# An attention and expert block on one core: late expert weights one to a unit, expert activations in another buffer, the last projection in two halves

### What is the reference?

```python
xn = layernorm(x)                     # x: 32 x 256 x 128, float32 (8192 tokens)
q  = xn @ Wq.T                        # 8 heads of 32
kv = xn @ Wkv_down.T                  # latent of 64
k, v = kv @ Wk_up.T, kv @ Wv_up.T
a  = softmax(q k^T / sqrt(32)) v @ Wo.T
e  = floor(x . wr + br) mod 8         # the expert of each token, 8 experts, F = 512
f  = relu(x @ W1[e] + b1[e]) @ W2[e] + b2[e]
return x + a(xn) + f(xn)              # both branches read the normalised x
```

### Which lines change?

- Late weights: one expert a unit in units 9 to 12 on ScalarE and VectorE (before: two each around units 10 and 12), with their loads from unit 8 and their stores from unit 10 to 13. The expert table `texp` is computed in units 7 and 8 in place of 13.
- The weights of the first seven tiles are loaded in unit 14; the first token groups ahead of the other transfers of unit 15.
- `hh` and `hl` lie in `padd`, the pair sums' buffer, and VectorE's two waits for `stk` transfers are gone.
- The last 12 transposed score tiles use four PSUM banks in place of two, so TensorE may run four ahead of the exponential.
- The last block's expert rows are added before its projection; normalisation, projection, addition and store go in two halves.

```diff
+    LATE = 9
-        hh = split[:, 0, :, :]
-        hl = split[:, 1, :, :]
+        hh, hl = (padd_f[:, 1024 * i:1024 * (i + 1)].bitcast(F16).rearrange("p (a n) -> p a n", a=4) for i in range(2))
...
+        def four_banks(u, n):
+            return isinstance(u, int) and 8 * u + n >= 8 * NU - 12
+
+        def st_bank(u, n):
+            return n % 4 if four_banks(u, n) else 2 + n % 2
...
             def early_weights(u):
-                if u == 9:
+                if u == LATE - 1:
                     for par in range(2):
                         sp.wait_ge(pool_scat[par], 128 * 2)
                     load_late(EARLY)
                     load_late(EARLY + 1)
-                if u == 11:
-                    store_late(EARLY)
-                    store_late(EARLY + 1)
-                    load_late(EARLY + 2)
-                    load_late(EARLY + 3)
-                    load_w2(0)
-                    load_w2(1)
-                if u == 12:
-                    load_w2(2)
-                    load_w2(3)
-                if u == 13:
-                    store_late(EARLY + 2)
-                    store_late(EARLY + 3)
+                for e in range(EARLY, E):
+                    if u == LATE + 1 + e - EARLY:
+                        store_late(e)
+                        if e + 2 < E:
+                            load_late(e + 2)
+                if u in (11, 12, 14):
+                    first = {11: 0, 12: 2, 14: 4}[u]
+                    load_w2(first)
+                    load_w2(first + 1)
                 if u == 14:
-                    load_w2(4)
-                    load_w2(5)
+                    first_weights()
+                if u == 15:
+                    load_w2(E - 2)
+                    load_w2(E - 1)
...
                     if half == 0 and u == NU // 2 - 1:
-                        first_tiles()
+                        for par in range(2):
+                            sp.wait_ge(pool_scat[par], 128 * 4)
+                        load_group(0)
+                        load_group(1)
...
-            for s in (NSB - 2, NSB - 1):
-                store_out(s, s * 4, s * SB)
-            sp.wait_ge(sp_out, 16 * NSB)
+            store_out(NSB - 2, NC - 8, NTOK - 2 * SB)
+            for bb in range(2):
+                sp.wait_ge(dve_out, NSB + bb)
+                first = NC - 4 + 2 * bb
+                sp.dma_start(rows_of(out_rows, first, 2), acc_of(first, 2)).then_inc(sp_out, 16)
+            sp.wait_ge(sp_out, 16 * (NSB + 1))
...  scalar engine
-                    late = {10: EARLY, 12: EARLY + 2}.get(u) if isinstance(u, int) else None
+                    late = isinstance(u, int) and LATE <= u < LATE + E - EARLY
...
-                    if late is not None:
-                        late_weights(late)
+                    if late:
+                        late_weights(EARLY + u - LATE)
...
-                    if late is not None:
-                        late_weights(late + 1)
...  vector engine
+            def last_experts():
+
+                dve.wait_ge(pool_g[1], (NSB - 2) * 32 + 64)
+                a4 = acc[:, NC - 4:NC, :]
+                V.scalar_tensor_tensor(a4, yg[:, 1, :, :], 1.0 / (WS * WS), a4, ALU.mult, ALU.add
+                                       ).then_inc(dve_part, 1)
+
+            def last_half(bb):
+                dve.wait_ge(dve_part, 1)
+                dve.wait_ge(pe_wo, NSB + bb)
+                a2 = acc[:, NC - 4 + 2 * bb:NC - 2 + 2 * bb, :]
+                V.tensor_tensor(a2, bank[7 - bb][:, 0:256].rearrange("p (c d) -> p c d", c=2), a2,
+                                ALU.add).then_inc(dve_out, 1)
...
-                            if u in (10, 12) and n == 7:
-                                late_low(EARLY + u - 10)
-                            if u in (11, 13) and n == 2:
-                                late_low(EARLY + u - 10)
-                            if u == 13 and n in (4, 6):
-                                tile_experts(n // 2 - 2)
+                            if LATE <= u < LATE + E - EARLY and n == 6:
+                                late_low(EARLY + u - LATE)
+                            if u in (7, 8) and n == 6:
+                                tile_experts(u - 7)
...
             finish_unit(NU // 2 - 1)
-            dve.wait_ge(sp_stk[1], 96 * (NIT // 2 + 1))
-            dve.wait_ge(sp_stk[2], 96 * (NIT // 2 + 1))
...
             expert_sum(NSB - 2, 0)
-            finish_unit(NU - 1)
-            residual(NSB - 1)
-            expert_sum(NSB - 1, 1)
+            normalise(2 * NU - 2, 0, 3, NSB - 1)
+            last_experts()
+            normalise(2 * NU - 1, 1, 3, NSB - 1)
+            for bb in range(2):
+                last_half(bb)
...  tensor engine, scores_T
-                if not (isinstance(u, int) and 8 * u + n < 2):
+                if four_banks(u, n) and 8 * u + n < 8 * NU - 10:
+                    pe.wait_ge(dve_max, 8 * NU)
+                elif four_banks(u, n):
+                    pe.wait_ge(act_exp, 8 * u + n - 3)
+                elif not (isinstance(u, int) and 8 * u + n < 2):
                     pe.wait_ge(act_exp, 8 * u + n - 1)
+                b = st_bank(u, n)
...
+            def last_proj(bb):
+
+                pe.wait_ge(dve_acc, NSB - 1)
+                pe.wait_ge(dve_on, 4 * NSB - 1 + bb)
+                for tc in (2 * bb, 2 * bb + 1):
+                    t = slice(tc * P, (tc + 1) * P)
+                    for g in range(NG):
+                        ins = mm(bank[7 - bb][:, tc % 2 * P:(tc % 2 + 1) * P], oT[:, 1, g, t], wo_s[:, g, :],
+                                 start=(g == 0), stop=(g == NG - 1))
+                ins.then_inc(pe_wo, 1)
...
-            out_proj(NSB - 1, 1, NU)
+            for bb in range(2):
+                last_proj(bb)
```

More of the change, by code:

```diff
@@ L235, in attention_moe_block @@
         dve_out = sem("dve_out")
+        dve_part = sem("dve_part")
         sp_out = sem("sp_out")
@@ L393, in load_w1, with first_weights @@
                 sp.dma_start(w1_f[:, t % NB, :], wsplit[bass.ds(e, 1), :, 0:W1E // 2].squeeze(0)).then_inc(sp_w1[t % NB], 16)
-            def first_tiles():
+            def first_weights():
                 sp.wait_ge(dve_rt, 3)
@@ L402, in first_tiles @@
                     load_w1(t, ex[t])
[L403 to L408, removed]
             def experts():
@@ L650, in exp @@
                     act.wait_ge(pe_pv, 2 * (u - 1) + bb + 1)
-                nc.scalar.activation(prob[:, bb, h, :, :].rearrange("p a c -> p (a c)"), bank[2 + n % 2],
+                nc.scalar.activation(prob[:, bb, h, :, :].rearrange("p a c -> p (a c)"), bank[st_bank(u, n)],
                                      ACT.Exp, scale=SCALE).then_inc(act_exp, 1)
@@ L1184, in scores_T @@
                     pe.wait_ge(sp_mrow, u * 16 + 16)
-                if not (isinstance(u, int) and 8 * u + n < 2):
+                if four_banks(u, n) and 8 * u + n < 8 * NU - 10:
[3 more added lines that the diff above has]
+                elif not (isinstance(u, int) and 8 * u + n < 2):
                     pe.wait_ge(act_exp, 8 * u + n - 1)
+                b = st_bank(u, n)
                 for kc in range(2):
                     t0 = bb * T
-                    ins = mm(bank[2 + n % 2][:, kc * T:(kc + 1) * T],
+                    ins = mm(bank[b][:, kc * T:(kc + 1) * T],
                              stk[0:97, k % 4, 0, h, t0 + kc * P:t0 + (kc + 1) * P],
```

### What does the profiler show before the change?

How to read it: one execution, slowest core, us unless ns; L and a number is a source line. 1 busy time by engine, 2 the same in 40 slices (tenths; PEclk the granted TensorE clock), 3 DMA queues, 4 the chain that set the end, 5 groups by cost and what they waited for, 6 DMA issues and landing times.

```text
span 542.4 us, 15156 instructions
## 1 busy us (share of the span) xinstructions
PE 467.0 (86%) x5014; PEld 325.9 (60%) x5014; DVE 418.7 (77%) x908; ACT 351.8 (65%) x872; POOL 373.3 (69%) x366
## 2 busy tenths in 40 slices
PE   2566277998999978898899999998899999999975
PEld 1245234564665654556799999995656656665624
DVE  5985188867778797886688888886798898898834
ACT  2678135657667767576577777775587677686643
POOL 4438212587888896962677777775988888898840
PEclk9995568899999999899899999999999999999969
DMA  7896621344554849559588888863466456677121
GB/s 225 282 232 265 168 67 51 83 94 101 117 107 106 203 98 290 166 147 271 159 258 260 263 260 253 260 196 93 99 133 136 124 134 139 123 142 140 51 78 40
DMA packets 82954, 87.00 MB, mean 160 GB/s; under 512 B 10608, under 2 KB 66384, under 8 KB 82896
## 3 DMA queue, kind: packets, MB, share of 16 engines
q1 hardware_dynamic: 78800, 77.86, 53.1%
q0 software_dynamic: 4096, 8.40, 6.3%
HBM read 38.87 MB, written 22.04 MB: 112 GB/s over the span
## 4 chain that ended last, share of the span: by engine, by line
PE 46%; issue 15%; POOL 13%; DVE 10%; ACT 5%; DMA 5%; SPq 2%; another core or an unknown queue 1%; POOLq 1%; ACTq 0%; DVEq 0%
POOL split L529 12%; PE psum L1205 10%; PE psum L1175 9%; PE psum L1189 8%; PE psum L1236 5%; PE psum L1220 5%; DVE negm L929 3%; PE psum L1123 3%; PE psum L1125 3%; PE psum L1124 3%; DMA stk<-mT 3%; DVE split L841 2%; DMA acc<-x 2%; SPq L311 2%; ACT prob L651 1%
## 5 line engine op out<-in xcount | busy, mean ns | idle before, releaser
L651 ACT ACTIVATE prob<-psum 128x512 f32<-128x512 f32 x256 | 150.1, 592 | 116.5 <-PE psum L1189 97.5
L929 DVE TENSOR_REDUCE negm<-psum 128x2 f16<-128x512 f32 x256 | 170.6, 684 | 64.2 <-PE psum L1175 45.8
L576 POOL TENSOR_TENSOR padd<-prob 128x512 f32<-128x512 f32 x104 | 125.9, 1210 | 61.2 <-ACT prob L651 58.2
L1189 PE MATMUL psum<-stk 97*128 97x256 f16 x512 | 101.1, 281 | 19.8 <-DMA stk<-mT 10.4
L1175 PE MATMUL psum<-stk 96*128 96x256 f16 x512 | 102.4, 284 | 11.9 <-DVE negm L929 10.8
L529 POOL TENSOR_TENSOR split<-xTl,split 128x512 f16<-128x512 f32 x72 | 83.5, 1159 | 36.2 <-DVE split L1030 36.2
L721 ACT ACTIVATE xTl<-psum,xn_all 128x128 f32<-128x128 f32 x288 | 82.2, 369 | 29.8 <-POOL split L529 21.5
L545 POOL DMA_INDIRECT xsort<-xn_all,pos x64 | 67.8, 1060 | 14.4 <-issue 13.2
L1175 PEld LDWEIGHTS psum<-stk 96*128 96x128 f16 x512 | 43.6, 100 | 53.0 <-DVE negm L929 23.5
L553 POOL DMA_INDIRECT xn_all<-ysort,pos x64 | 65.7, 1026 | 13.9 <-issue 8.1
L1205 PE MATMUL psum<-prob,vt 128*32 128x256 f32 x1024 | 71.1, 397 | 0.0
(11 more groups left out here) (155 smaller groups left out, 893.9 us busy)
## 6 DMA issues: line engine op xcount, KB each, us to landing
stk<-split SPq DMA_DIRECT2D x192, 128.0 KB
xn_all<-wsplit SPq DMA_DIRECT2D x72, 258.0 KB, 4.3
xsort<-oT SPq DMA_DIRECT2D x9, 512.0 KB, 4.3
xTh<-xsort SPq DMA_DIRECT2D x18, 256.0 KB, 4.2
ysort<-xTh SPq DMA_DIRECT2D x18, 256.0 KB, 4.3
out<-acc SPq DMA_DIRECT2D x16, 256.0 KB
acc<-x SPq DMA_DIRECT2D x3, 1024.0 KB, 8.7
xn_all<-W SPq DMA_DIRECT2D x8, 256.0 KB
```

The costliest lines, as they stand in the source:

```text
L576: nc.gpsimd.tensor_tensor(padd[:, bb, hs], prob[:, bb, hs, 0, :], prob[:, bb, hs, 1, :], ALU.add).then_inc(pool_add, 1)
L651: nc.scalar.activation(prob[:, bb, h, :, :].rearrange("p a c -> p (a c)"), bank[2 + n % 2], ACT.Exp, scale=SCALE).then_inc(act_exp, 1)
L929: V.tensor_reduce(negm[:, k % 2, col:col + 2], bank[n % 2].rearrange("p (a c) -> p a c", a=2), AX.X, ALU.max, negate=True).then_inc(dve_ma ...
L1189: ins = mm(bank[2 + n % 2][:, kc * T:(kc + 1) * T], stk[0:97, k % 4, 0, h, t0 + kc * P:t0 + (kc + 1) * P], stk[0:97, k % 4, 1, h, t0:t0 + ...
```

### What were the times without the change?

| what | value |
|---|---|
| profiled execution's own time; its span | 544.22; 542.4 us |
| TensorE matmul busy | 467.0 us (86%) |
| VectorE busy | 418.7 us (77%) |
| ScalarE busy | 351.8 us (65%) |
| GpSimd busy | 373.3 us (69%) |
| VectorE busy in 181 to 202 us (units 9 to 11) | 19.41 of 21 us; DMA share 0.59 |
| VectorE busy in 208 to 222 us (units 11 and 12) | 12.99 of 14 us; DMA share 0.77 |
| DMA share in 246 to 260 us (into the expert stage) | 0.95 |
| last projection on TensorE, from 536.29 us | 2.02 us |
| `residual` and `expert_sum` after it, from 538.35 us | 0.69 and 0.69 us |
| from the end of the last of them (539.76 us) to the end of the span | 2.64 us |

### What happened to the run time?

Faster: a run takes 3.2% less time than it did.

The changed kernel takes 526.55 us (median of ten, 523.76 to 531.17) against 544.61 us (median of ten, 542.20 to 548.82): a ratio of 0.9675, 95% interval 0.9638 to 0.9713, that is 15.6 to 19.7 us less. The profiled execution took 527.6 us, its span is 525.6 us. Forecast were 535 us and no less than 529.5 us: the direction was right, the size was not. Medians are of all executions of a kernel, while ratios leave out those in the chip's slower state (more than 1.5% above the kernel's fastest), which matters only for the run with the activations moved alone, where two of ten are left out and the other eight have a median of 539.6 us.

The account below looks back on a forecast made before the run. The chain of waits was taken to pass through three changed places, with VectorE over 90% busy in units 9 to 13: 3.5 + 3 + 4.5 = 11 us, from 545.1 to 534 us, shaded to 535; range 529.5 to 541.5 us.

Parts of the forecast that it names:

- The step that failed: Units 9 to 13: VectorE over 90% busy, splits only spread; about half of 7.7 us lost stays, 3.5 us gained.
- The start of the expert stage: TensorE's 1.31 us token wait and about 1.9 us of VectorE's 2.27 us stack-transfer wait go; together 3 us.
- the removal of VectorE's waits: Start of expert stage: of VectorE's 2.27 us wait for stack transfers, about 1.9 us should go.
- The other term: Start of expert stage: TensorE's 1.31 us wait for first tokens should go, tokens no longer queuing behind seven weight blocks.
- The end: Last tiles and last projection: some 3 us from four banks plus 1.5 us from halves, 4.5 us together.
- Four banks in place of two for the last transposed tiles: Before exponential pairs ScalarE idled 2.49 and 2.26 us; some 3 us of this goes, the rest becomes TensorE's work.
- The last projection in halves: Half of 2.02 us moves under normalisation, one 0.69 us addition moves ahead, the other is halved: 1.5 us.
- The shading of 1 us for a low granted clock: Tail: forecast raised from 534 to 535 us, because TensorE at a low granted clock may keep its bubbles.
- The counter-case of 547 us: Splits in four units find no slack and 1.8 MB of weights in unit 14 delay stack transfers; slower, chance 0.06.

### Why was the forecast right about the direction and too small?

The kernel became 18.1 us faster (544.6 to 526.6 us; 15.6 to 19.7 us), where 10 us were forecast and 15.6 us at most. The stretches of eight traces account for 14.7 us: 6.8 us in units 6 to 15, 1.8 us at the start of the expert stage, 6.1 us at the end. The other 3.4 us are within what single executions differ by (the untouched stretch up to unit 5 alone took 132.3 to 137.4 us) and are put down to no part. The 14.7 us alone would have ended at 529.9 us, barely inside the forecast's range; the lower edge was missed by the terms below and by what stays unplaced.

**The main cause** of the gain is the new place and order of the four late experts. With this part alone the kernel took 537.0 against 543.7 us (ratio 0.9873, 0.9806 to 0.9940); between the projections of units 5 and 13, four executions with it have 83.6 to 84.7 us, two without it 89.1 and 90.5 us (5.5 us in the mean), and 1.3 us more go between units 13 and 15, where the expert table and the last stores used to be (that these two are the reason was not tested).

**The step that failed** took VectorE for saturated in these units and its work for merely spread, so that half of the 7.7 us lost there would stay and 3.5 us would be gained; 5.2 us of the 7.7 went. It read the loss as a matter of VectorE's busy share. But between the projections of units 9 and 13 VectorE was busy for 85% of the time before and 87% after, and its work there did shrink, from 41.1 to 37.8 us, largely since the splits ran into fewer of GpSimd's additions and the expert table had moved away. What cost the time was where two of the four splits stood in VectorE's program: right before the normalisation on which TensorE's transpose of the maxima waits. In units 11 and 13 TensorE stood there for 4.5 us in all. Two runs show it. With one split a unit, evenly spread, but each in that early slot, the changed kernel took 535.9 us: half of the whole gain was lost, although VectorE was busy for only 73% of that stretch. With only those two splits moved four steps later in the kernel before, it took 540.4 against 545.0 us (ratio 0.9924, 0.9893 to 0.9955); in its one trace units 10 to 13 took 46.1 in place of 48.2 us. Why the late slot costs so little is argued, not shown: the maxima are taken 13 tiles ahead, so there is time until the next one is needed. A second cost can stand behind the first: in the old order eight transfers of 256 KB and six of 128 KB went out in one burst, and the small row of maxima behind them let TensorE wait 2.7 us in the run with the moved splits. In the new order with the late slot neither wait of this size is left. After it the two pairs of units 10 to 13 need 43.3 us, only 2.5 us over twice 20.37 us. Up to 2 us of the 5.5 may be luck: both executions with the old order untouched had a pause of VectorE at unit 12 whose cause is open.

**The start of the expert stage** was forecast at 3 us and gives 1.8 us in the mean. That the removal of VectorE's waits would count was judged rightly: with the activations in the other buffer alone the ratio was 0.9921 (0.9872 to 0.9971), about 4 us where 1.9 us were forecast, while GpSimd's first operation came 1.5 us sooner; the size is uncertain by more than the term. The other term, "the tokens no longer queue behind seven weight blocks", was false, and the diff could have told it: the end of unit 14's list of transfers is followed at once by the start of unit 15's, so the weights still go out just ahead of the tokens (issued at 234.0 and 238.0 us). TensorE's wait for the tokens even grew from 1.31 to 2.24 us. Why is open: with equally fast units and the old list of transfers it was 1.58 us, with slower units and the new list 1.97 us. After the longer wait the values and sums ran at a granted clock of 0.70, so for a part of the time at the level of 1.2 GHz, and the same 52 matmuls took 5.1 in place of 3.5 us; the two together take back what the removed wait of 2.27 us gave, and GpSimd's first operation comes 12.1 us behind the last projection, before 11.7 us. With the tokens really issued first both went and GpSimd began 3.5 us sooner, but the second layer's last weights then came 3.8 us late, and the kernel took 530.8 us.

**The end** was forecast at 4.5 us and gives 6.1 us. Four banks in place of two for the last transposed tiles were forecast at 3 us; with two banks put back the last stretch is 3.1 us longer and the time 4.0 us. The last projection in halves was forecast at 1.5 us and gives 2.3 us behind the last full projection: the term was mis-sized. The 0.7 us left over were not tried alone. The shading of 1 us for a low granted clock went the wrong way: between the projection of unit 29 and the last full one the clock was 0.78 before and 1.00 after, and TensorE's work there went from 18.5 to 15.3 us. The five traces with two banks have 0.78 to 0.92, the three with four banks 1.00, so the low clock goes with the waits that two banks bring; how low it falls is not settled by them, since two banks put back gave 0.92.

The counter-case of 547 us did not arise. Its weights pulled into unit 14 could not hold up the stack transfers more than before, as they kept their place in the queue; its splits that find no slack came true only in the run with the early slot.

### What carries over to other kernels?

Before side work is put on an engine that others wait for, look up which of its instructions release another engine, and put the side work behind them; the busy share tells whether it fits, not what it costs. A transfer is moved only if its place in the queue's own list changes: read the list across the boundary of the loop's turns, and ask of every consumer which of the transfers behind it will now be last. Price a wait of TensorE with the clock behind it: where, in these eight executions, it had stood 1.0 to 1.6 us for the first tokens, or not at all, the 3.5 to 3.7 us behind had a granted clock of 1.00, and where it had stood 2.0 to 3.0 us, 0.55 to 0.65.

### What did the runs show of the hardware?

VectorE's split of 128x1024 takes 1.21 us when none of GpSimd's additions is under way as it starts, and twice that when one of 1.3 us starts with it. In the changed kernel, VectorE:

```profile
178.05 2.45 DVE L984 SCALAR_TENSOR_TENSOR xn_all<-xn_all 128x1024 f16<-128x1024 f32 x1
...
188.28 1.22 DVE L984 SCALAR_TENSOR_TENSOR xn_all<-xn_all 128x1024 f16<-128x1024 f32 x1
```

and GpSimd beside it:

```profile
178.11 1.30 POOL L581 TENSOR_TENSOR padd<-prob 128x512 f32<-128x512 f32 x1
...
188.82 1.81 POOL L581 TENSOR_TENSOR padd<-prob 128x512 f32<-128x512 f32 x1
```

In the second pair VectorE came first by half a microsecond, and the addition took 0.5 us longer. The Trainium skill, SBUF — State Buffer, in the section on the two separate sides, says that a VectorE operation with two inputs in SBUF and a GpSimd operation that reads SBUF take one pair of ports in turns, each for a whole instruction, the one that starts first going first. The durations agree, with 1.21 us unhindered and 2.45 us beside an addition of 1.30 us; the starts do not show the order, since VectorE's stands 0.06 us ahead in the first pair and it was VectorE that waited.

In four of the eight profiled executions VectorE stood still once at the start of a unit (3.11 to 3.58 us, releaser unknown to the profile), and ScalarE with it. In the kernel before, TensorE's last score tile ahead of the pause had ended at 206.6 us, and VectorE started on the next maxima only 2 us later; the idle time in brackets is the pause:

```profile
208.57 0.69 DVE L929 TENSOR_REDUCE negm<-psum 128x2 f16<-128x512 f32 x1 [3.11 <-remote]
208.61 0.60 ACT L651 ACTIVATE prob<-psum 128x512 f32<-128x512 f32 x1 [3.24 <-PE psum L1189]
```

It came three times at unit 12, in kernels with a split in the early slot, and once at unit 8, in the run with the two moved splits, where nothing of the late weights is at work. VectorE had none in the four others. The late weights are not needed for such a stall: in the kernel before, ScalarE alone had an idle time of 3.87 us with an unknown releaser at 123.15 us, at the start of unit 4, in code that no kernel here changes. What causes it is open, and so is whether the new order keeps it away from unit 12 or these four were lucky; it would be 2 us of the 5.5.
